# The signs of the adjacency columns, transposed by TensorE or by transfers from SBUF to SBUF

## The chip, the core and the metric

One NeuronCore of a Trainium2 chip runs the whole program. TensorE (PE) multiplies and transposes, VectorE (DVE) and GpSimd (POOL) do elementwise work, ScalarE (ACT) does activations, and SyncE (SP) issues all transfers of this kernel. Each engine works through its own queue in order and waits on semaphores. The metric is the device time of one execution in microseconds (us); lower is better.

## The reference

The inputs are x, 8 x 2048 x 256 in float32, and adj, 8 x 2048 x 2048 in int32, which holds 0 or 1 (a 1 in one place of 256). The layer is a graph attention block:

```
h       = relu(layernorm(x))
allowed = (adj > 0) | (transpose(adj) > 0) | eye
q, k, v = heads(h @ Wqkv.T + bqkv)                  # 8 heads of 32
attn    = softmax(where(allowed, q.k / sqrt(32), -inf))
h1      = layernorm(h + (attn @ v) @ Wo.T + bo)
out     = x + layernorm(h1 + relu(h1 @ W1.T + b1) @ W2.T + b2)
```

What matters here is `allowed`: it joins adj with its own transpose, so for each tile of the mask the kernel needs one tile of adj as it lies (the rows) and one tile transposed (the columns).

## The kernel before, in words

**Units and steps.** The work is cut into 32 units n = 0 to 31, each one batch b and 512 queries (T = 512). A unit has 32 steps: two groups of four heads, and in each group 16 tiles of 128 keys. In a step PE makes the scores of four heads (`scores`, L807, a 128x512 PSUM slot each), ACT takes their exponential in place (L1119), DVE multiplies them by the mask into `probs` (`masked_step`, L1214), and POOL adds the probs of two steps (`pair`, L1514), so that PE has fewer denominators to sum (L820); PE multiplies the probs by V (L837). The score of a head in step s waits until DVE has masked the same head of step s - 1.

**What runs between the steps.** While unit n is in attention, the engines also do the output projection and the MLP of unit n - 1 (`post`), its last normalisation (`final`), the first layer and the Q, K, V of chunk n + 4 (`prep`), and the mask of unit n + 1. Each of these is cut into pieces, and the tables `PE_AT`, `ACT_AT`, `DVE_AT`, `POOL_AT` and `SP_AT` give the place of each piece: a key is the piece, the value the step and the phase of the step (PE: after the first two scores, after the last two, at the end; ACT and DVE: after the first half or the second; POOL: the pair of steps and a phase; SP: the step alone, as an order only). The tables are written out in the kernel; nothing is decided at run time. Unit 0 has tables of its own (`..._FIRST`), and what goes ahead of it stands in `..._START`.

**The mask.** The mask of a unit is made in eight pieces p of 2 x 128 keys and 512 queries. For piece p:

- SP loads `adj_cols` (`load_cols`, L546, 512 KB) when the piece before has been signed, and `adj_rows` (`load_rows`, L552, 512 KB) when the mask piece before has been made. There is one buffer of each.
- ACT writes the sign of the columns (`sign`, L989) as one byte each, two keys side by side in a 16-bit word: `sign_words`, 128 x 512 words, the first half of the buffer `cols_sign`. It waits for the load and until PE has transposed the piece before.
- PE transposes the words (`mask_transposes`, L753, pieces M0 to M7): four transposes of 128 x 128 words into one of two PSUM banks. The banks are shared in turn with every other piece of PE that is not attention; a bank is taken when its last user has been drained.
- Where the diagonal lies in the rows (two of the eight pieces), POOL sets it first (`mark_diagonal`, L1459).
- DVE makes the mask (`mask_piece`, L1195): one instruction over 128 x 1024, out = max(rows > 0, transposed signs), one byte each, with the rows from SBUF and the signs from the PSUM bank. Then it waits for its own result, and only then raises `mask_made`:

```
use.wait_filled(dve)
...
dve.scalar_tensor_tensor(out=mask[:, at:at + PK, :], in0=adj_rows[:], scalar=0.0,
                         in1=use.turned_signs(), op0=ALU.is_gt, op1=ALU.max).then_inc(use.drained, 1)
dve.wait_ge(use.drained, use.uses_before + 1)
dve.sem_inc(mask_made, 1)
```

**What waits for it.** The first masked step of unit n + 1 waits for all eight pieces. The next load of rows waits for `mask_made`. PE's next user of the bank waits for its drain.

**One more instruction that the prediction uses.** `scale_context` (L1238, two per unit) multiplies `ctxT` by `rden` on DVE, 128 x 512 in float32; both lie in SBUF. `post` adds a PSUM bank and `y` (L1264, two per unit, 128 x 512 in float32), one of each memory. `inverse_deviation` (L1449) is a tiny power on POOL, one each for x, y and z.

Of the kernel before, what the change touches and what calls it, by code (L numbers as in the profile page):

```python
# [12 lines left out]
F8 = mybir.dt.float8e4  # L13
ALU = mybir.AluOpType
# [34 lines left out]

PE_AT = {"T0": (0, 2), "T1": (0, 2), "Q0a": (2, 0), "Q0b": (2, 0), "Q1a": (2, 1), "Q1b": (2, 1), "M0": (3, 1),
# [9 lines left out]

ACT_AT = {"sign0": (1, 0), "T0": (1, 1), "z_eps": (1, 1), "T1": (1, 1), "copy1": (1, 1), "Q0": (2, 0),
# [6 lines left out]

DVE_AT = {"zs3": (1, 0), "z_agg": (1, 0), "turn1": (1, 1), "recip1": (2, 0), "M0": (3, 0), "scale1": (3, 1),
# [4 lines left out]

POOL_AT = {"z_pow": (0, 0), "diag0": (0, 1), "zg": (1, 2), "diag1": (2, 1), "zo": (2, 2), "y_pow": (3, 2),
# [3 lines left out]

SP_AT = {"vg1": 0, "rows0": 0, "q1": 0, "cols1": 1, "k1_0": 1, "k1_1": 1, "k1_2": 1, "rows1": 2, "cols2": 7,
# [3 lines left out]

# [73 lines left out]
class Parts:  # L160
# [15 lines left out]
    def piece(self, tag):  # L176

        if tag[0] in "TQKVN":
            return self.prep is not None
        if tag[0] == "M":  # L180
            return self.mask is not None
        return self.post is not None


def gnn_layer(nc, x, adj, wqkvT, bqkv, woT, bo, g1, b1n, w1T, b1, w2T, b2, g2, b2n, out):
# [56 lines left out]
    with stack:  # L242
# [43 lines left out]
        adj_cols = sb("adj_cols", [P, TJ, PK * P], I32)  # L286


        cols_sign = sb("cols_sign", [P, TJ, PK * P], BF16)
        sign_words = cols_sign[:].rearrange("p j c -> p (j c)")[:, 0:T]  # L290
        sign_bytes = sign_words.bitcast(F8).rearrange("p (j c k) -> p j k c", k=PK, c=P)

        xh = sb("xh", [P, TJ, D], F32)
        y = sb("y", [P, TJ, D], F32)
# [79 lines left out]
        rows_marked = sem("rows_marked")  # L374
        cols_loaded = sem("cols_loaded")
        cols_signed = sem("cols_signed")
        mask_made = sem("mask_made")

        q_loaded = [sem(f"q_loaded{g}") for g in range(G)]
# [47 lines left out]

        N_QKV = 2
        N_WEIGHTS = 12

        def wait(eng, semaphore, value):
            if value > 0:
# [106 lines left out]
        def _(sp):  # L539
# [3 lines left out]
            def load_cols(k, p):  # L543
# [2 lines left out]
                sp.dma_start(adj_cols[:], adj[b, q * T:(q + 1) * T, p * PK * P:(p + 1) * PK * P]  # L546
                             .rearrange("(j p) t -> p j t", p=P)).then_inc(cols_loaded, 16)

            def load_rows(k, p):
                wait(sp, mask_made, k * PIECES + p)  # L550
                b, q = divmod(k, QT)
                sp.dma_start(adj_rows[:], adj[b, p * PK * P:(p + 1) * PK * P, q * T:(q + 1) * T]  # L552
                             .rearrange("(k p) t -> p k t", p=P)).then_inc(rows_loaded, 16)
# [81 lines left out]
            for u in units:  # L635
                n = u.n
                b, q = divmod(n, QT)
                for i in range(STEPS):
                    for tag in u.at(SP_STEPS, i):
# [23 lines left out]
                        elif tag == "cols0":  # L663
                            if u.mask is not None and u.mask + 1 < UNITS:
                                load_cols(u.mask + 1, 0)
                        elif name[:4] == "rows" and u.mask is not None:
                            load_rows(of(tag, u.mask)[1], int(name[4]))
                        elif name[:4] == "cols" and u.mask is not None:
# [312 lines left out]
        def _(act):  # L981
            def sign(k, p):
                act.wait_ge(cols_loaded, 16 * (k * PIECES + p + 1))
                if k or p:
                    (mask_bank(k, p - 1) if p else mask_bank(k - 1, PIECES - 1)).wait_filled(act)
                else:
                    act.wait_ge(half_made, 1)

# [190 lines left out]
        def _(dve):  # L1179
# [5 lines left out]
                a.then_inc(aggregated, 1)  # L1185

            def mask_piece(k, p):
                use = mask_bank(k, p)
                use.wait_filled(dve)
                if p // 2 == k % QT:  # L1190
                    dve.wait_ge(rows_marked, 2 * k + p % 2 + 1)
                else:
                    dve.wait_ge(rows_loaded, 16 * (k * PIECES + p + 1))
                at = (k % 2) * KT + p * PK
                dve.scalar_tensor_tensor(out=mask[:, at:at + PK, :], in0=adj_rows[:], scalar=0.0,  # L1195
                                         in1=use.turned_signs(), op0=ALU.is_gt, op1=ALU.max).then_inc(use.drained, 1)
                dve.wait_ge(use.drained, use.uses_before + 1)
                dve.sem_inc(mask_made, 1)

            def masked_step(n, i, half):  # L1200
                s = n * STEPS + i
# [419 lines left out]
```

## Time and profile before

| | |
|---|---|
| median of 3 runs | 4100.52 us (4096.72 to 4103.6) |
| the profiled execution | 4098.75 us |
| its span | 4097.0 us |
| PE busy | 3895.6 us, 95% |
| POOL busy | 3443.8 us, 84% |
| DVE busy | 3291.3 us, 80% |
| ACT busy | 3074.8 us, 75% |
| DMA queues, share of 16 engines | 42.8% |

Busy is the time in which an engine had an instruction in hand. The ends of matmuls are modelled, so PE's share is an upper bound. A group of instructions is named by line, engine, operation, what it writes and reads, and its count; then come the busy time in us, the mean of one in ns, and the idle time before them with what ended it. PEld is the weight load of PE, which runs beside its matmuls.

### The profile page before, as it was taken

The page shows a single profiled execution, that of the slowest core. Times are in us where ns is not written, and L with a number is a line of the kernel's source. Part 1 is how long each engine was busy: PE and PEld are TensorE (multiplying, and loading weights), DVE is VectorE, ACT ScalarE, POOL GpSimd, SP SyncE. Part 2 cuts the span into 40 slices and gives each one's busy share as a digit, 9 for nine tenths or more (in the row PEclk, how much of TensorE's full clock was granted, in tenths as well). Part 3 has the DMA queues.
Part 4 walks back from the last instruction along what each step waited for, and adds up shares of the span by engine and source line. Part 5 has one row for each costly group of instructions (what it writes and reads, how often), then busy time and mean ns, then how long its engine had stood idle before and what let it go on. Part 6 is the DMA issues. An engine that isn't in the chain of part 4 may idle for free.

```text
span 4097.0 us, 62795 instructions
## 1 busy us (share of the span) xinstructions
PE 3895.6 (95%) x22148; PEld 1673.4 (41%) x22148; DVE 3291.3 (80%) x5620; ACT 3074.8 (75%) x5698; POOL 3443.8 (84%) x1737
## 2 busy tenths in 40 slices
PE   6799999999999999999999999999999999999996
PEld 3234444344444444444344444344444434333333
DVE  3578888888888888888888888888888888887873
ACT  5677777877777877777877777777777887676762
POOL 3589888889888888888889888888988889887785
PEclk9999999999999999999999999999999999999998
DMA  7644355343543446334454335544364433523200
GB/s 218 197 138 124 98 165 150 124 129 119 157 132 124 129 135 172 108 121 125 146 167 124 104 118 150 163 126 129 107 166 137 129 122 118 154 88 98 88 21 16
DMA packets 441947, 526.03 MB, mean 128 GB/s; under 512 B 22305, under 2 KB 352033, under 8 KB 441633
## 3 DMA queue, kind: packets, MB, share of 16 engines
q1 hardware_dynamic: 441632, 522.02, 42.8%
q8 instruction: 176, 2.88, 0.3%
q14 instruction: 139, 1.13, 0.1%
HBM read 404.50 MB, written 117.44 MB: 127 GB/s over the span
## 4 chain that ended last, share of the span: by engine, by line
PE 66%; DVE 15%; ACT 9%; issue 4%; DMA 2%; POOL 2%; SPq 1%; DVEq 0%; POOLq 0%; ACTq 0%
PE ctx_ps L837 20%; PE slot L807 15%; DVE probs L1214 12%; PE bank L877 10%; PE den_ps L820 8%; ACT slot L1119 6%; PE bank L773 4%; PE bank L868 3%; PE bank L781 2%; DVE mask L1195 2%; PE bank L851 2%; ACT cols_sign L989 1%; DMA adj_cols<-in_adj 1%; POOL pairs L1514 1%; PE bank L753 1%
## 5 line engine op out<-in xcount | busy, mean ns | idle before, releaser
L1214 DVE TENSOR_TENSOR probs<-slot,mask 128x512 f32<-128x512 f32 x4096 | 2568.7, 682 | 656.9 <-ACT slot L1119 620.7
L1514 POOL TENSOR_TENSOR pairs<-probs 128x1024 f32<-128x1024 f32 x1024 | 2418.3, 2377 | 448.4 <-DVE probs L1214 436.8
L1119 ACT ACTIVATE slot<-slot 128x512 f32<-128x512 f32 x4096 | 2156.7, 586 | 814.9 <-PE slot L807 808.6
L807 PE MATMUL slot<-q_stack,k_stack 128*128 128x512 f16 x4096 | 1230.4, 383 | 96.5 <-DVE probs L1214 88.3
L837 PE MATMUL ctx_ps<-probs,v_sb 128*32 128x512 f32 x8192 | 993.7, 603 | 0.0
L807 PEld LDWEIGHTS slot<-q_stack,k_stack 128*128 128x128 f16 x4096 | 356.4, 97 | 1115.3 <-DVE probs L1214 704.8
L868 PE MATMUL bank<-yT,w_sb 128*128 128x512 f32 x1024 | 510.1, 602 | 9.5 <-ACT yT L1068 1.2
L877 PE MATMUL bank<-w_sb,mlp 128*128 128x256 f32 x2048 | 495.3, 383 | 0.6 <-DVE mask L1195 0.4
L820 PE MATMUL den_ps<-pairs,ones 128*32 128x512 f32 x3584 | 463.0, 595 | 5.0 <-POOL pairs L1514 5.0
L877 PEld LDWEIGHTS bank<-w_sb,mlp 128*128 128x128 f32 x2048 | 382.0, 190 | 99.2 <-issue 26.5
L837 PEld LDWEIGHTS ctx_ps<-probs,v_sb 128*32 128x32 f32 x8192 | 217.1, 109 | 450.4 <-issue 351.9
L1195 DVE SCALAR_TENSOR_TENSOR mask<-adj_rows,bank 128x1024 uint8<-128x1024 int32 x256 | 309.7, 1210 | 33.2 <-PE bank L753 19.5
L989 ACT ACTIVATE cols_sign<-adj_cols,minus_half 128x1024 fp8e4<-128x1024 int32 x256 | 296.7, 1159 | 20.0 <-DMA adj_cols<-in_adj 19.9
L1521 POOL TENSOR_TENSOR pairs<-pairs 128x1024 f32<-128x1024 f32 x128 | 300.3, 2370 | 0.0
L773 PE MATMUL bank<-mlp,wqkv_sb 128*128 128x512 f32 x496 | 250.1, 611 | 14.9 <-ACT mlp L1011 7.5
L868 PEld LDWEIGHTS bank<-yT,w_sb 128*128 128x128 f32 x1024 | 188.5, 191 | 138.8 <-issue 80.9
L820 PEld LDWEIGHTS den_ps<-pairs,ones 128*32 128x32 f32 x3584 | 116.3, 111 | 277.5 <-issue 265.0
L1077 ACT ACTIVATE mlp<-bank,mlp_bias 128x512 f32<-128x512 f32 x256 | 178.2, 696 | 12.4 <-PE bank L868 12.2
L851 PE MATMUL bank<-wo_sb,ctxT 128*128 128x256 f32 x512 | 127.8, 384 | 4.9 <-DVE ctxT L1238 4.9
L781 PE MATMUL bank<-wqkv_sb,mlp 128*128 128x256 f32 x496 | 123.5, 384 | 5.9 <-DVE mask L1195 5.4
L773 PEld LDWEIGHTS bank<-mlp,wqkv_sb 128*128 128x128 f32 x496 | 96.3, 196 | 79.5 <-issue 40.0
L1020 ACT ACTIVATE mlp<-bank,qk_bias 128x512 f32<-128x512 f32 x128 | 88.7, 693 | 44.0 <-PE bank L773 43.7
(105 smaller groups left out, 2341.1 us busy)
## 6 DMA issues: line engine op xcount, KB each, us to landing
adj_cols<-in_adj SPq DMA_DIRECT2D x256, 512.0 KB, 3.6
adj_rows<-in_adj SPq DMA_DIRECT2D x256, 512.0 KB, 4.7
qk_dram<-mlp SPq DMA_DIRECT2D x64, 512.0 KB, 4.3
q_stack<-qk_dram SPq DMA_DIRECT2D x256, 128.0 KB, 4.2
k_stack<-qk_dram SPq DMA_DIRECT2D x56, 512.0 KB, 7.7
yT<-in_x SPq DMA_DIRECT2D x33, 512.0 KB, 3.9
qk_dram<-mlp SPq DMA_DIRECT2D x64, 256.0 KB, 2.5
y<-h_dram SPq DMA_DIRECT2D x32, 512.0 KB, 5.4
```

The costliest lines, as they stand in the source:

```text
L773: mm = pe.matmul(use.tile[:], wqkv_sb[:, k, o * D + g * P:o * D + (g + 1) * P], place.hT[:, k, :], start=(k == 0), stop=(k == KD - 1))
L807: pe.matmul(slots[half][:, e, :], k_stack[:, h, kt * P:(kt + 1) * P], q_stack[:, h, :], start=True, stop=True).then_inc(scored, 1)
L820: mm = pe.matmul(den_ps[DH * j:DH * (j + 1), :], ones[:, 0:DH], pairs[:, m % 2, j, :], start=(k == begin), stop=(k == end - 1))
L837: mm = pe.matmul(ctx_ps[DH * j:DH * (j + 1), :], v_sb[:, kt, DH * h:DH * (h + 1)], probs[:, s % PR, j, :], start=(kt == 0), stop=(kt == KT ...
L868: mm = pe.matmul(use.tile[:], w1_sb[:, k, c * P:(c + 1) * P], yT[:, k, :], start=(k == 0), stop=(k == KD - 1))
L877: mm = pe.matmul(use.tile[:, 0:D], mlp[:, hidden(c), j * P:(j + 1) * P], w2_sb[:, c, :], start=(c == 0), stop=(c == FC - 1))
L989: act.activation(sign_bytes, adj_cols[:].rearrange("p j (k c) -> p j k c", c=P), ACT.Sign, bias=minus_half[:, 0:1], saturate=False).then_i ...
L1119: act.activation(slots[half][:, e, :], slots[half][:, e, :], ACT.Exp, scale=EXP_SCALE) \
L1195: dve.scalar_tensor_tensor(out=mask[:, at:at + PK, :], in0=adj_rows[:], scalar=0.0, in1=use.turned_signs(), op0=ALU.is_gt, op1=ALU.max).th ...
L1214: dve.tensor_tensor(probs[:, s % PR, j, :], slots[half][:, e, :], mask[:, at, :], ALU.mult) \
L1514: gp.tensor_tensor(pairs[:, m % 2, heads], probs[:, a, heads], probs[:, a + 1, heads], ALU.add) \
L1521: gp.tensor_tensor(pairs[:, 1, heads], pairs[:, 0, heads], pairs[:, 1, heads], ALU.add) \
```

## The change

From the third unit's mask on (k > 1, so for units 2 to 31), the words are transposed by a transfer. SP issues it (`turn_cols`) from `sign_words` to `turned_words`, which is the second half of `cols_sign`, 128 x 512 words to 128 x 512 words, with the transpose done on the way. It waits until the piece is signed and until DVE has made the mask piece before, which frees `turned_words`. ACT's sign then waits for the transfer of the piece before (`cols_turned`) and not for PE. DVE waits for `cols_turned`, reads the rows and the turned signs both from SBUF, and raises `mask_made` with the instruction itself. PE has no piece M left outside of the start and unit 0, so the banks have 8 users fewer in each unit. The masks of units 0 and 1 are made as before. All five tables `..._AT` are set anew; those of unit 0 stay.

```
+        turned_signs = turned_words.bitcast(F8).rearrange("p (t k) -> p k t", k=PK)
...
+            def turn_cols(k, p):
+                sp.wait_ge(cols_signed, k * PIECES + p + 1)
+                if k > 2 or p:
+                    sp.wait_ge(mask_made, k * PIECES + p)
+                sp.dma_start(turned_words.rearrange("p (j t) -> p j t", t=P), sign_words, transpose=True) \
+                    .then_inc(cols_turned, 16)
...
-                if k or p:
-                    (mask_bank(k, p - 1) if p else mask_bank(k - 1, PIECES - 1)).wait_filled(act)
+                g = k * PIECES + p
+                if g > TURNED:
+                    act.wait_ge(cols_turned, 16 * (g - TURNED))
+                elif g:
+                    mask_bank(*divmod(g - 1, PIECES)).wait_filled(act)
...
+                if k > 1:
+                    dve.wait_ge(cols_turned, 16 * (k * PIECES + p + 1 - TURNED))
...
+                if k > 1:
+                    dve.scalar_tensor_tensor(out=mask[:, at:at + PK, :], in0=adj_rows[:], scalar=0.0,
+                                             in1=turned_signs, op0=ALU.is_gt, op1=ALU.max).then_inc(mask_made, 1)
```

`TURNED` is 16, the pieces of the first two masks. The places of the mask's pieces in a unit, before and after:

| piece | 0 | 1 | 2 | 3 | 4 | 5 | 6 | 7 |
|---|---|---|---|---|---|---|---|---|
| sign (ACT), before | 1.0 | 4.1 | 7.1 | 13.1 | 18.0 | 20.1 | 25.1 | 28.0 |
| sign (ACT), after | 0.1 | 5.1 | 7.1 | 13.1 | 17.1 | 19.1 | 23.1 | 28.0 |
| M (PE), before | 3.1 | 7.1 | 11.0 | 14.1 | 19.0 | 22.0 | 26.2 | 30.1 |
| turn (SP, order only), after | 1 | 5 | 8 | 14 | 16 | 19 | 24 | 30 |
| M (DVE), before | 3.0 | 7.0 | 11.0 | 14.0 | 18.1 | 22.0 | 26.1 | 31.0 |
| M (DVE), after | 4.1 | 7.0 | 12.0 | 15.1 | 19.1 | 22.1 | 26.1 | 29.1 |

(4.1 is step 4, second half.) The other pieces move by a step or so at most places; none is added or dropped.

## Rows read from the trace of the kernel before

**Rows 1.** The page, busy time of each engine.

```profile
PE 3895.6 (95%) x22148; PEld 1673.4 (41%) x22148; DVE 3291.3 (80%) x5620; ACT 3074.8 (75%) x5698; POOL 3443.8 (84%) x1737
```

**Rows 2.** The page, chain that ended last, share of the span.

```profile
PE 66%; DVE 15%; ACT 9%; issue 4%; DMA 2%; POOL 2%; SPq 1%; DVEq 0%; POOLq 0%; ACTq 0%
PE ctx_ps L837 20%; PE slot L807 15%; DVE probs L1214 12%; PE bank L877 10%; PE den_ps L820 8%; ACT slot L1119 6%; PE bank L773 4%; PE bank L868 3%; PE bank L781 2%; DVE mask L1195 2%; PE bank L851 2%; ACT cols_sign L989 1%; DMA adj_cols<-in_adj 1%; POOL pairs L1514 1%; PE bank L753 1%
```

**Rows 3.** Windows of 500 us: busy by engine, clock, DMA share; the fourth.

```profile
2500.00:3000.00 500.00, 490.09 (x2823) 210.87 (x2816) 418.96 (x717) 390.13 (x725) 438.09 (x220) 1.00 0.45 134
```

**Rows 4.** Groups by line: busy, mean ns, idle before and its releasers.

```profile
L1514 POOL TENSOR_TENSOR pairs<-probs 128x1024 f32<-128x1024 f32 x1024 | 2418.3, 2377 | 448.4 <-DVE probs L1214 436.8 <-PE den_ps L820 2.5
L1195 DVE SCALAR_TENSOR_TENSOR mask<-adj_rows,bank 128x1024 uint8<-128x1024 int32 x256 | 309.7, 1210 | 33.2 <-PE bank L753 19.5 <-POOL adj_rows L1459 8.4 <-DMA adj_rows<-in_adj 5.2
L989 ACT ACTIVATE cols_sign<-adj_cols,minus_half 128x1024 fp8e4<-128x1024 int32 x256 | 296.7, 1159 | 20.0 <-DMA adj_cols<-in_adj 19.9
L753 PE MATMUL bank<-ident,cols_sign 128*128 128x128 bf16 x1024 | 100.6, 221 | 21.9 <-POOL ident L1530 13.1 <-ACT mlp L1020 2.9 <-ACT cols_sign L989 1.9
```

**Rows 5.** Line 1195: who waited for it (us, times).

```profile
  PE bank L773: 10.5, 5
  PE bank L781: 9.1, 4
  PE bank L766: 2.7, 1
```

**Rows 6.** Waits: who waited for whom, us in total, times, longest.

```profile
PEld slot L807 <- DVE probs L1214: 704.8, 1397, 2.6
```

**Rows 7.** Lines 1238, 1264 and 1449: min/median/max ns, first and last start.

```profile
L1238 DVE TENSOR_TENSOR ctxT<-ctxT,rden x64: 680/1872/2482, 178.4 to 4029.9; 128x512 f32<-128x512 f32 x64
L1264 DVE TENSOR_TENSOR y<-bank,y x64: 677/686/694, 256.6 to 4038.1; 128x512 f32<-128x512 f32 x64
L1449 POOL TENSOR_TENSOR x_rstd<-x_var_eps,minus_half x32: 1017/1465/1476, 13.0 to 3374.0; 128x4 f32<-128x4 f32 x32
L1449 POOL TENSOR_TENSOR y_rstd<-y_var_eps,minus_half x32: 1010/1020/1042, 265.3 to 4041.0; 128x4 f32<-128x4 f32 x32
```

**Rows 8.** Timeline of DVE: start us, us, instructions merged, idle before.

```profile
2026.06 1.89 DVE L1238 TENSOR_TENSOR ctxT<-ctxT,rden 128x512 f32<-128x512 f32 x1
...
2029.06 1.21 DVE L1195 SCALAR_TENSOR_TENSOR mask<-adj_rows,bank 128x1024 uint8<-128x1024 int32 x1
2030.41 3.68 DVE L1214 TENSOR_TENSOR probs<-slot,mask 128x512 f32<-128x512 f32 x6
```

**Rows 9.** Timeline of POOL in the same stretch.

```profile
2025.02 2.37 POOL L1514 TENSOR_TENSOR pairs<-probs 128x1024 f32<-128x1024 f32 x1 [1.83 <-DVE probs L1214]
2027.35 1.46 POOL L1449 TENSOR_TENSOR x_rstd<-x_var_eps,minus_half 128x4 f32<-128x4 f32 x1
```

**Rows 10.** Chain that ended last, in order of time: start, us, what.

```profile
2015.28 0.40 PE bank L753 x4
2044.38 0.22 PE bank L753 x4
```

**Rows 11.** DMA issues: count, KB each, median us to landing.

```profile
adj_cols<-in_adj SPq DMA_DIRECT2D x256, 512.0 KB, 3.6
q_stack<-qk_dram SPq DMA_DIRECT2D x256, 128.0 KB, 4.2
k_stack<-qk_dram SPq DMA_DIRECT2D x56, 512.0 KB, 7.7
qk_dram<-mlp SPq DMA_DIRECT2D x64, 256.0 KB, 2.5
```

**Rows 12.** Waits of SP's queue: us in total, times, longest.

```profile
SPq L546 <- ACT cols_sign L989: 1056.6, 182, 10.2
```

**Rows 13.** Timeline of SP: start us, us, one load's issue.

```profile
2040.94 0.39 SPq L546 DMA_DIRECT2D adj_cols<-in_adj  x1
```

More of the change, by code:

```diff
@@ L42 @@
 QUADS = {"pool": (5, 6), "dve": ()}
-PE_AT = {"T0": (0, 2), "T1": (0, 2), "Q0a": (2, 0), "Q0b": (2, 0), "Q1a": (2, 1), "Q1b": (2, 1), "M0": (3, 1),
[9 rows of a table removed]
-ACT_AT = {"sign0": (1, 0), "T0": (1, 1), "z_eps": (1, 1), "T1": (1, 1), "copy1": (1, 1), "Q0": (2, 0),
[6 rows of a table removed]
-DVE_AT = {"zs3": (1, 0), "z_agg": (1, 0), "turn1": (1, 1), "recip1": (2, 0), "M0": (3, 0), "scale1": (3, 1),
[4 rows of a table removed]
-POOL_AT = {"z_pow": (0, 0), "diag0": (0, 1), "zg": (1, 2), "diag1": (2, 1), "zo": (2, 2), "y_pow": (3, 2),
[3 rows of a table removed]
-SP_AT = {"vg1": 0, "rows0": 0, "q1": 0, "cols1": 1, "k1_0": 1, "k1_1": 1, "k1_2": 1, "rows1": 2, "cols2": 7,
[3 rows of a table removed]
+PE_AT = {"T0": (0, 1), "T1": (0, 2), "Q0a": (1, 2), "Q0b": (2, 0), "Q1a": (2, 2), "Q1b": (2, 2), "K0a": (4, 1),
[8 rows of a table added]
+ACT_AT = {"T0": (0, 1), "sign0": (0, 1), "T1": (1, 1), "z_eps": (1, 1), "copy1": (1, 1), "Q0": (2, 1),
[6 rows of a table added]
+DVE_AT = {"zs3": (0, 1), "z_agg": (1, 0), "turn1": (1, 1), "recip1": (2, 1), "scale1": (3, 1), "M0": (4, 1),
[4 rows of a table added]
+POOL_AT = {"diag0": (0, 0), "z_pow": (0, 1), "zg": (2, 0), "zo": (2, 1), "diag1": (2, 1), "low_Q": (2, 2),
[3 rows of a table added]
+SP_AT = {"rows0": 0, "q1": 0, "k1_0": 0, "k1_1": 0, "k1_2": 0, "vg1": 1, "turn0": 1, "cols1": 2, "rows1": 2,
[5 rows of a table added]
 PE_FIRST = {"T0.2": (0, 2), "T1.2": (0, 2), "N.1": (0, 2), "K0a.2": (1, 0), "K0b.2": (1, 1), "K1a.2": (1, 1),
@@ L180, in piece @@
         if tag[0] == "M":
-            return self.mask is not None
+            return True
         return self.post is not None
@@ L289, in gnn_layer @@
         cols_sign = sb("cols_sign", [P, TJ, PK * P], BF16)
-        sign_words = cols_sign[:].rearrange("p j c -> p (j c)")[:, 0:T]
+        sign_words, turned_words = (cols_sign[:].rearrange("p j c -> p (j c)")[:, i * T:(i + 1) * T] for i in range(2))
         sign_bytes = sign_words.bitcast(F8).rearrange("p (j c k) -> p j k c", k=PK, c=P)
+        turned_signs = turned_words.bitcast(F8).rearrange("p (t k) -> p k t", k=PK)
         xh = sb("xh", [P, TJ, D], F32)
@@ L376, in gnn_layer @@
         cols_signed = sem("cols_signed")
+        cols_turned = sem("cols_turned")
         mask_made = sem("mask_made")
@@ L429, in gnn_layer @@
         N_WEIGHTS = 12
+        TURNED = 2 * PIECES
         def wait(eng, semaphore, value):
@@ L665, in _ @@
                                 load_cols(u.mask + 1, 0)
+                        elif name[:4] == "turn" and u.mask is not None:
+                            turn_cols(u.mask, int(name[4]))
                         elif name[:4] == "rows" and u.mask is not None:
@@ L1187, in mask_piece @@
             def mask_piece(k, p):
-                use = mask_bank(k, p)
-                use.wait_filled(dve)
+                if k > 1:
+                    dve.wait_ge(cols_turned, 16 * (k * PIECES + p + 1 - TURNED))
+                else:
+                    use = mask_bank(k, p)
+                    use.wait_filled(dve)
                 if p // 2 == k % QT:
@@ L1194, in mask_piece @@
                 at = (k % 2) * KT + p * PK
[L1195 to L1198, printed above, removed]
+                if k > 1:
+                    dve.scalar_tensor_tensor(out=mask[:, at:at + PK, :], in0=adj_rows[:], scalar=0.0,
+                                             in1=turned_signs, op0=ALU.is_gt, op1=ALU.max).then_inc(mask_made, 1)
+                else:
+                    dve.scalar_tensor_tensor(out=mask[:, at:at + PK, :], in0=adj_rows[:], scalar=0.0,
+                                             in1=use.turned_signs(), op0=ALU.is_gt, op1=ALU.max) \
+                        .then_inc(use.drained, 1)
+                    dve.wait_ge(use.drained, use.uses_before + 1)
+                    dve.sem_inc(mask_made, 1)
             def masked_step(n, i, half):
```

51 rows, old and new, of tables (ACT_AT, DVE_AT, PE_AT, POOL_AT) are left out of this document.

## The prediction

> **What bounds the kernel now.** I read the busy times first [rows 1]: PE has an instruction in hand for 95% of the span, but POOL for 84% and DVE for 80%. In the steady part the numbers are tighter: in a window of 500 us PE is busy for 490, POOL for 438.1 (88%), DVE for 419.0 (84%), at the full clock (2.4 GHz) [rows 3]. So this is no kernel of one bound: four engines are coupled step by step, since a score waits for the masked probs of the step before. The chain of waits says how often each is what the end waits for: PE 66%, DVE 15%, ACT 9%, POOL 2% [rows 2]. Then I read the groups that the change touches [rows 4]. The transposes are 100.6 us of PE, of which the chain holds 1% of the span, 41 us. The mask on DVE is 309.7 us, of which the chain holds 2%, 80 us: a quarter of a mask's time is paid. Last I looked for the nearest thing to the new form of the mask, an instruction of DVE with both inputs in SBUF, and found that it costs more than its work; that is the heart of this forecast.
>
> 240 of the 256 pieces change (30 of 32 units). The profiled execution took 4098.75 us, 1.8 us under the median of 4100.52, so I add the sum to 4098.75 and 1.8 at the end. What can be told from no change here is about 0.2%, 8 us.
>
> **1. PE loses four transposes a piece.** Busy: 100.6 x 240/256 = 94 us. That is an upper bound, as ends are modelled; on the chain four cost 0.22 to 0.40 us [rows 10], and the share of the chain is 41 x 240/256 = 38 us, the lower one. The rest lies beside waits of PE for other engines. I take 38.
>
> **2. The banks have fewer users.** The next user of a bank waited for the mask to drain it: 10.5 + 9.1 + 2.7 = 22 us of idle PE [rows 5], times 240/256, 21 us. These are gone, and so are PE's waits before L753 other than the 13.1 us at the start, 8.8 us at most [rows 4]. Bounds 0 and 30; I take 21. Late next would be the same bank's other drains, which the new places may bring closer.
>
> **3. DVE no longer waits for its own mask.** The mask at 2029.06 takes 1.21, but the next instruction starts at 2030.41, 1.35 later. The six after it run in 3.68, so 0.60 from start to start where one takes 0.68: they overlap by 0.08 [rows 8]. Without the wait the next would start 1.13 after the mask: 0.22 us less, 240 times, 53 us of DVE.
>
> **4. The mask reads twice from SBUF, beside POOL.** Two instructions of DVE have one size, 128x512 in float32. L1264 reads a bank and SBUF and takes 677 to 694 ns, 64 times. L1238 reads SBUF twice and takes 680 at least, 1872 in the median, 2482 at most [rows 7]. In the timeline the slow one starts at 2026.06 and ends at 2027.95; POOL's pair runs until 2025.02 + 2.37 = 2027.39 [rows 8, 9]. So it stood still until POOL was done, and then needed 0.56. POOL's next instruction, a tiny power, began at 2027.35 and took 1.46 where the same for y takes 1.02 [rows 7, 9]: now POOL stood still, for 0.44. Each of the two holds off the other for a whole instruction.
>
> The Trainium skill says this in SBUF - State Buffer, "Who interferes with whom": a DVE instruction with two SBUF inputs contends with a GpSimd instruction that reads SBUF, and the later one blocks. By that rule the mask of before, with one input in PSUM, is free of it, and its 1186 to 1224 ns bear that out; the mask of after is not.
>
> The price: POOL is inside an instruction for 88% of the time [rows 3], mostly one of 2.377 us [rows 4], so the mean wait is 0.88 x 2.377 / 2 = 1.05 us, less the 0.12 by which a blocked one is shorter after its wait (0.56 against 0.68): 0.93 us. Bounds: 0 (if the new places all fall in POOL's gaps; the fastest L1238 is such a one) and 1.8 us (the slowest). The mean of L1238, 1311 less 680, gives 0.63. I take 0.93, as eight places a unit average over POOL's phases better than two. That is 223 us of DVE, less the 53 of step 3: 170 us more, 0.71 a mask.
>
> What of it is paid? At least the quarter of a mask's time that the chain holds now. At most all. 1397 of the 4096 score loads, a third, already wait for DVE with no slack [rows 6], and a stop of up to 2.4 us outlasts what slack the others have, so it is above a third; DVE's idle time behind a mask gives some back. I take 45%: 77 us. Bounds: 0.25 x (0 - 53) = -13, and 223 - 53 = 170.
>
> **5. POOL stands still too.** When a mask has waited for POOL, it holds off POOL's next instruction for 1.0 to 1.1 us, if that one is ready, some 4 times in 5: 240 x 0.8 x 1.05 = 200 us, and POOL goes from 88% to about 93% of the steady part. The chain holds 2% of POOL now; nearest to it I take 5% of 200, 10 us. Bounds 0 and 60 (as often on the chain as DVE will be).
>
> **6. The transfer itself.** SP issues one more per piece: about 0.39 us [rows 13], 8 a unit, 3 us of 122 (L1238 starts at 178.4 and 4029.9, 31.5 units apart [rows 7]); SP spends 1056.6 us waiting on the sign alone [rows 12], so the issue costs nothing. The wait of `turn_cols` holds back what follows it in SP's queue; mostly that is the next load of columns, which waits for the same sign anyway. The landing counts. A transfer of 128 KB takes 4.2 us (four issued together), one of 256 KB 2.5 [rows 11]; no transposing one is in this trace. The places leave, from sign to mask, 1.5 steps at pieces 1 and 7, and two or more elsewhere: 1.5 x 122/32 = 5.7 us, less the sign's 1.16 [rows 4], 4.6 us. So 4.2 is just hidden: I take 0. Its bounds: 0 below; above, a transfer as late as the 7.7 us of a K load [rows 11] makes pieces 1 and 7 wait 3.1 us and pieces 3 and 4 (two steps, 6.5 us) 1.2: 30 x (6.2 + 2.4) = 258 us of DVE, half of it paid.
>
> The Trainium skill (VectorE: DVE Perf Modes, "The three transpose paths") gives 1309 ns for a 128x128 transpose by a transfer; four of them would be an estimated 5.2 us. By that page pieces 1 and 7 would be late by 0.6 us, 36 us of DVE and some 16 in the sum. No run so far shows it.
>
> **7. ACT and the rest.** The sign is the same; it waits for the transfer of the piece before and not for PE. Signs lie at least two steps apart (7.6 us), so this ends in time if the transfer takes under 6.5. The moved pieces I price at 0, with bounds of 20 us either way: a place changes what waits, not the work.
>
> **The sum.** -38 - 21 + 77 + 10 + 0 = +28 us. 4098.75 + 28 = 4127; with 1.8, 4128 us, 0.7% slower.
>
> **The rivals.**
>
> A, faster: the blocking exists but falls on slack. With eight pieces fewer the tables may put the masks where POOL waits (it idles 12% of the steady part) and DVE is ahead. Then step 4 is paid at its lowest share: 0.25 x 170 = 43, or less than nothing where the gaps are hit, -13; step 1 gives up to 94 as PE with 95% is closest to full. In the middle: -38 - 28 (half of what is left of step 1's 94) - 21 + 15 (between 43 and -13) + 5 (POOL) = -67, 4034 us with the 1.8. For it: PE's 66% of the chain against DVE's 15%. Against it: POOL is inside an instruction for seven eighths of the time.
>
> B, clearly slower: the transfer is late. This is one mechanism: DVE takes its queue in order, so a mask that waits for its words holds back the probs behind it and with them PE's scores. It decides from 4.6 us on. At 7 us, pieces 1 and 7 are 2.4 late and 3 and 4 are 0.5 late, 174 us of DVE, half paid, 87 on top of the sum: 4215 us. For it: SP's queue is one, and the turned words go behind loads of 512 KB. Against it: those of 128 and 256 KB land in 2.5 to 4.2 now.
>
> C, no change within 8 us: gains and losses cancel; between the forecast and A, 4100 us.
>
> **How the numbers follow.** Forecast (slower by 0.2 to 1.8%): 40%. B: 17%. A: 31%. C: 12%. So faster 0.31, same 0.12, slower 0.57. The likeliest case's own range is 4108 to 4175, from the paid share of step 4 between 33% and 70%. The range to hold 8 of 10 takes in the nearer two thirds of A and half of B: 4022 to 4215.
>
> **What would show it.** Step 1: L753 has 64 instructions in place of 1024, and PE's busy time is lower by 90 us. Step 3: the next instruction starts right behind the mask. Step 4: L1195's kind of mask has a mean near 2.1 us and a spread from 1.2 to 3.6, and DVE's busy time rises by some 200 us; if its mean stays at 1.2, my forecast is wrong and A is right. Step 5: POOL's pairs have a mean of about 2.5 and some at 3.4. Step 6: the median landing of the turned words, under 4.6 us, and few waits of DVE for them; if it is over 6, B. The forecast is also wrong, with its steps right, if DVE's stops are seen but PE's idle time before the scores has not grown.

## The result, and the profile after

The changed kernel takes 4191.19 us (4188.25 to 4197.64), the one before 4101.33 in the same runs: 1.0221 times as long, 95% interval 1.0209 to 1.0233, 90 us slower. The forecast was slower by 28 us: the sign was right and the time lies inside the stated range, but the size is off by a factor of three, so the sum failed. Times of other kernels below are medians, and each ratio is to the kernel before on the same chip, with its 95% interval.

The page of the changed kernel: busy times, then the chain that ended last [rows 1, 2], then three groups [rows 4].

```profile
PE 3864.5 (92%) x21188; PEld 1621.1 (39%) x21188; DVE 3549.7 (85%) x5620; ACT 3093.0 (74%) x5698; POOL 3620.0 (86%) x1737
...
PE 33%; POOL 26%; DVE 22%; issue 10%; ACT 7%; DVEq 0%; DMA 0%; POOLq 0%; SPq 0%; ACTq 0%
POOL pairs L1540 17%; DVE probs L1240 16%; PE ctx_ps L852 10%; PE slot L822 7%; PE den_ps L835 5%; DVE mask L1217 5%; PE bank L892 5%; PE bank L883 4%; ACT slot L1137 4%; POOL pairs L1547 4%; PE bank L788 2%; POOL mlp L1500 2%; POOL z L1524 1%; POOL z L1528 1%; ACT y L1074 1%
...
L1540 POOL TENSOR_TENSOR pairs<-probs 128x1024 f32<-128x1024 f32 x1024 | 2548.9, 2509 | 433.9 <-DVE probs L1240 424.6
...
L1217 DVE SCALAR_TENSOR_TENSOR mask<-adj_rows,cols_sign 128x1024 uint8<-128x1024 int32 x240 | 606.2, 2526 | 0.0
```

The mask takes 2526 ns in place of 1210, POOL's pairs 2509 in place of 2377, and PE's share of the chain has halved, while POOL's went from 2% to 26%. DVE never stood idle for want of turned words (the 0.0 at the end). The lines of the mask, the transfer and the transposes that are left, with min/median/max in ns, and the landing of the transfers:

```profile
L1217 DVE SCALAR_TENSOR_TENSOR mask<-adj_rows,cols_sign x240: 1204/2426/3404, 251.5 to 3992.7; 128x1024 uint8<-128x1024 int32 x120
...
L559 SPq DMA_TRANSPOSE cols_sign<-cols_sign x240: 1188/1190/4325, 236.8 to 3987.2; - x120
...
L768 PE MATMUL bank<-ident,cols_sign x64: 216/219/314, 13.5 to 218.8; 128*128 128x128 bf16 x64
...
DMA to landing us min/median/max: 2.4/3.9/7.5
```

The same window as [rows 3] shows PE with 472 us of 500, DVE with 443 and POOL with 449, in place of 490, 419 and 438:

```profile
2500.00:3000.00 500.00, 472.22 (x2607) 199.45 (x2606) 443.33 (x693) 384.07 (x709) 448.99 (x215) 1.00 0.50 138
```

And this is how long the scores' weight loads wait for DVE, in place of the 704.8 us of [rows 6]:

```profile
PEld slot L822 <- DVE probs L1240: 920.9, 1625, 1.9
```

PE lost work and gained idle time: it waits longer for the masked probs.

In what follows, a hold is what [rows 8, 9] showed: of two instructions, one on DVE with both inputs in SBUF and one on GpSimd, the later stands still until the earlier has ended. One mask in the timeline shows how the mask comes to stand still. DVE first, then POOL:

```profile
2070.28 2.48 DVE L1240 TENSOR_TENSOR probs<-slot,mask 128x512 f32<-128x512 f32 x4 [0.68 <-ACT slot L1137]
2072.69 2.42 DVE L1217 SCALAR_TENSOR_TENSOR mask<-adj_rows,cols_sign 128x1024 uint8<-128x1024 int32 x1
2075.03 2.47 DVE L1240 TENSOR_TENSOR probs<-slot,mask 128x512 f32<-128x512 f32 x4
```

```profile
2071.65 5.67 POOL L1540 TENSOR_TENSOR pairs<-probs 128x1024 f32<-128x1024 f32 x2 [2.40 <-DVE probs L1240]
```

POOL's pair of the first two heads starts at 2071.65, when DVE has masked these two. DVE masks the other two and comes to the mask 1.04 us later, at 2072.69, when POOL has 1.3 us of its 2.37 left. That is 2.42 for the mask instead of 1.2, and then the second pair is held: 5.67 for two, where two take 4.7. The phase is no chance, as it repeats from unit to unit: this piece, number 4, takes 2416 to 2431 ns in all 30 units. Of the 240 masks, 234 start while POOL is inside an instruction. The means of pieces 1 to 7 lie between 2.35 and 2.66 us; piece 0 meets another instruction of POOL (on `z`) and has 3.24.

### The profile page after: what moved, and what is told of

It reads as the page before. It is cut to its first block, busy times and chain, and to the rows that moved or that the text cites. A ratio compares the mean times of both kernels' runs of the same rounds, so it can differ in the third digit from the quotient of the medians.

```text
span 4195.8 us, 60874 instructions
## 1 busy us (share of the span) xinstructions
PE 3864.5 (92%) x21188; PEld 1621.1 (39%) x21188; DVE 3549.7 (85%) x5620; ACT 3093.0 (74%) x5698; POOL 3620.0 (86%) x1737
## 2 busy tenths in 40 slices
DMA packets 572504, 557.44 MB, mean 133 GB/s; under 512 B 152864, under 2 KB 482592, under 8 KB 572192
## 4 chain that ended last, share of the span: by engine, by line
PE 33%; POOL 26%; DVE 22%; issue 10%; ACT 7%; DVEq 0%; DMA 0%; POOLq 0%; SPq 0%; ACTq 0%
POOL pairs L1540 17%; DVE probs L1240 16%; PE ctx_ps L852 10%; PE slot L822 7%; PE den_ps L835 5%; DVE mask L1217 5%; PE bank L892 5%; PE bank L883 4%; ACT slot L1137 4%; POOL pairs L1547 4%; PE bank L788 2%; POOL mlp L1500 2%; POOL z L1524 1%; POOL z L1528 1%; ACT y L1074 1%
## 5 line engine op out<-in xcount | busy, mean ns | idle before, releaser
L1540 POOL TENSOR_TENSOR pairs<-probs 128x1024 f32<-128x1024 f32 x1024 | 2548.9, 2509 | 433.9 <-DVE probs L1240 424.6
L1217 DVE SCALAR_TENSOR_TENSOR mask<-adj_rows,cols_sign 128x1024 uint8<-128x1024 int32 x240 | 606.2, 2526 | 0.0
L883 PE MATMUL bank<-yT,w_sb 128*128 128x512 f32 x1024 | 484.8, 597 | 4.8 <-ACT yT L1086 1.2
L1547 POOL TENSOR_TENSOR pairs<-pairs 128x1024 f32<-128x1024 f32 x128 | 316.6, 2496 | 0.0
L788 PE MATMUL bank<-mlp,wqkv_sb 128*128 128x512 f32 x496 | 252.3, 615 | 14.1 <-ACT mlp L1029 7.1
L866 PEld LDWEIGHTS bank<-wo_sb,ctxT 128*128 128x128 f32 x512 | 98.8, 194 | 34.5 <-issue 22.8
```

The source lines that it names most:

```text
L788: mm = pe.matmul(use.tile[:], wqkv_sb[:, k, o * D + g * P:o * D + (g + 1) * P], place.hT[:, k, :], start=(k == 0), stop=(k == KD - 1))
L883: mm = pe.matmul(use.tile[:], w1_sb[:, k, c * P:(c + 1) * P], yT[:, k, :], start=(k == 0), stop=(k == KD - 1))
L1540: gp.tensor_tensor(pairs[:, m % 2, heads], probs[:, a, heads], probs[:, a + 1, heads], ALU.add) \
L1547: gp.tensor_tensor(pairs[:, 1, heads], pairs[:, 0, heads], pairs[:, 1, heads], ALU.add) \
```

## The experiments

The theories: (1) the hold between the mask and GpSimd is the loss, paid as DVE's time (1a) or as GpSimd's (1b); (2) the transfers or the new places are the loss; (3) PE's saved work is worth nothing. A share "paid" is the rise of the kernel's time over the time that was added to an engine.

**The hold alone, put into the kernel before.**

```
+        spare_words = cols_sign[:].rearrange("p j c -> p (j c)")[:, T:2 * T]     # memset to 0 once
...
+                signs = spare_signs if k > 1 else use.turned_signs()
```

> The kernel before, with PE's transposes, its waits and its places as they are; only the mask instruction of units 2 to 31 takes its second input from a constant buffer of zeros in SBUF instead of from the PSUM bank (so the mask holds the rows alone). Theory 1 (the two SBUF inputs of the mask and GpSimd hold each other off, and that is the whole loss): mask mean 2.1 to 2.6 us in place of 1.21, pairs mean about 2.5 in place of 2.38, and the time rises by more than the change itself did, as nothing is gained back on PE: 4200 to 4290 us. Theory 2 (the loss comes from the transfers or from the new places): mask mean 1.2, time within 10 us of 4101; or a longer mask that falls on slack, 4101 to 4130.

Measured: 4253.85 us, 1.0373 (1.0356 to 1.039), +153. Nothing but the place of one operand differs (the mask leaves out the columns). The group of its page:

```profile
L1199 DVE SCALAR_TENSOR_TENSOR mask<-adj_rows,cols_sign 128x1024 uint8<-128x1024 int32 x240 | 474.5, 1977 | 19.1 <-PE bank L756 15.0
```

So the hold exists at the old places too, but it is shorter there: 0.77 us a mask, against 1.32 in the changed kernel. 1977 less 1210 ns is 184 us of DVE in 240 masks, and the kernel is 153 us slower, 83% of it. Part of that rise may come another way than through DVE's queue; the halves below come back to it.

**DVE's time alone, the same kernel.** The mask instruction is run twice from the bank, the first into a spare buffer.

```
+                if k > 1:
+                    dve.scalar_tensor_tensor(out=spare_signs, in0=adj_rows[:], scalar=0.0,
+                                             in1=use.turned_signs(), op0=ALU.is_gt, op1=ALU.max)
```

> The kernel before, with the mask instruction of units 2 to 31 run twice, both times with the signs from the PSUM bank (the first writes a spare buffer). DVE is longer by about 1.13 us a mask, 271 us in all, as with a mask that waits for GpSimd, but GpSimd is never held off. Theory 1a (only DVE's added time is paid): the rise is near that of the mask from SBUF, 80 to 130% of it. Theory 1b (GpSimd's standing still is what is paid, since the chain of the changed kernel runs through its pairs for 17%): the rise is at most 60% of it. Theory 2: within 15 us of 4101.

Measured: 4294.9 us, 1.0473 (1.0455 to 1.049), +194. DVE's busy time is 3548.8 us, 257 more, so 75% is paid, and POOL's pairs stay at 2377 ns. So DVE's time is paid without any hold of GpSimd, though PE was busy 95%; that is 1a, as far as a mask that also frees its bank 1.2 us later can show it.

**No transpose at all.** The masks of units 2 to 31 have no piece M on PE, and DVE waits for ACT's sign in its place. Two attempts had a mask that still met GpSimd; a third had not. The mask of the first attempt, which leaves out the columns:

```
-                                         in1=use.turned_signs(), op0=ALU.is_gt, op1=ALU.max).then_inc(use.drained, 1)
+                    dve.tensor_scalar(mask[:, at:at + PK, :], adj_rows[:], 0.0, 0.0, ALU.is_gt, ALU.max) \
+                        .then_inc(mask_made, 1)
```

> The kernel before, at its own places, without any transpose of the signs in units 2 to 31: no TensorE pieces M, no transfers, no bank used, and the mask made from the rows alone by an instruction with one SBUF input, which raises its semaphore itself (the mask leaves out the transposed columns). It is what the change could gain if nothing of it cost anything. The prediction's steps 1 to 3 expect -38 - 21 and a quarter to a half of 53 us less: 4015 to 4035 us. A rival: with the other engines as loaded as they are, PE's lost work is worth nothing: 4085 to 4105. If the mask instruction takes about 0.6 us and not 1.2, it runs in another mode and the gain is an upper bound.

> As the kernel without any transpose of the signs at the places of before (e3_no_turn), whose mask instruction took 671 ns at its fastest and up to 2918, so it too waited for GpSimd; here it covers 511 of the 512 queries, which should keep it in the plain mode (about 1.2 us, free of GpSimd). The mask leaves out the transposed columns and the last query. Theory 1 (steps 1 to 3 of the prediction hold, -38 - 21 and part of 53): 4010 to 4040 us. Theory 3 (PE's work is worth nothing here, only DVE's time is paid: 72% of the 271 us of the doubled mask were): 0.72 x 53 = 38 us less, about 4063. If it stays at 4090 to 4105 neither holds.

Measured: 4097.73 us, 0.9996 (0.9986 to 1.0006), and with 511 queries 4119.91 us, 1.0042 (1.0028 to 1.0057). The first lands in the range of its rival (4085 to 4105), the second in none of its ranges, and neither tells why, because the instruction was not the one I wanted. It takes 671 and 675 ns at its fastest, but 2918 and 2916 at most, and the pairs are held (2456 and 2448 ns), so these tell of yet another instruction that meets GpSimd, not of the gain. With 511 queries:

```profile
L1201 DVE TENSOR_SCALAR mask<-adj_rows x240: 675/1308/2916, 245.8 to 3927.6; 128x1022 uint8<-128x1022 int32 x120
```

The Trainium skill (VectorE: DVE Perf Modes, "Mode 2x_2P") has a one-source operation between SBUF places read through both ports when the outermost dimension is even; that was 2 with 512 and with 511 queries. Both traces agree: at their fastest the two take a little over half of the 1210 ns of the mask with two inputs.

The clean one:

```
+                    dve.tensor_reduce(mask[:, at, :], adj_rows[:].rearrange("p k t -> p t k"), AX.X, ALU.max)
```

> The kernel before at its own places, without any transpose of the signs in units 2 to 31, as before; the mask is now a reduction over pairs of rows (1024 elements read from SBUF once, half of the mask written, the columns left out), which should take about 1.2 us and leave GpSimd alone; the instruction itself raises the semaphore. With 511 queries the earlier try still ran at 675 ns and still met GpSimd, so this is the clean one. Theory 1 (steps 1 to 3 of the prediction): 4010 to 4045 us. Theory 3 (PE's work is worth nothing, DVE's 53 us at 72% are): about 4063. If it lands at 4090 or more, the gain of the change is nothing at these places.

Measured: 4064.63 us, 0.991 (0.9895 to 0.9925), -36; the reduction takes 1217 to 1275 ns and the pairs are at 2376. This is what steps 1 to 3 are worth together at the old places. It is the value that theory 3 named, 4063, by way of DVE's own wait; the next run prices that wait by itself.

**Step 3 alone.**

```
-                dve.wait_ge(use.drained, use.uses_before + 1)
-                dve.sem_inc(mask_made, 1)
...
-                wait(sp, mask_made, k * PIECES + p)
+                if k or p:
+                    mask_bank(*divmod(k * PIECES + p - 1, PIECES)).wait_drained(sp)
```

> The kernel before, whole and with its output, but DVE does not wait for its own mask: the load of rows and the first masked step wait on the banks' drains instead. Step 3 of the prediction: the next instruction of DVE starts 0.22 us earlier, 256 times, 56 us of DVE. Paid at 25 to 50%: 14 to 28 us less, 4073 to 4088. Paid at 72%, as the doubled mask's time was: 4061. If nothing of it is paid: 4101.

Measured: 4079.45 us, 0.9948 (0.9934 to 0.9961), -22, as step 3 at 45% had it (24). If the two gains add up, what is left for steps 1 and 2 is 4079 - 4065 = 15 us, give or take 8 by the two intervals, where the prediction had 59. So theory 3 is near, but not all of it.

**The changed kernel with less of the hold, and without it.**

> The changed kernel, with its transfers, its waits for them and its places, but the mask of units 2 to 31 is made from the rows alone, 511 of 512 queries, with one SBUF input (so the transposed columns are left out). Only the hold between the mask and GpSimd is taken away. Theory 1 (that hold is the whole loss): 4000 to 4060 us, the same as without any transpose at the old places, within 20. Theory 2 (transfers or places cost as well): 4100 us or more.

> The changed kernel with its transfers, waits and places, and the mask of units 2 to 31 as that same reduction (1.2 us, free of GpSimd; the columns left out). The mask that still met GpSimd at 1976 ns in place of 2526 gave 4080. Theory 1 (the hold between mask and GpSimd is the whole loss, and grows steadily with its length): 1.3 us less a mask and no hold on the pairs, 3960 to 4030 us. Theory 2 (a remainder belongs to transfers or places): 4060 us or more.

The first replaces the mask by the one-source instruction that still meets GpSimd (mean 1976 ns in place of 2526): 4080.05 us, 0.9945 (0.9928 to 0.9961), between the two expectations. The second, with the reduction, is free of it: 4006.8 us, 0.9769 (0.9754 to 0.9784). Its mask and its chain:

```profile
L1217 DVE TENSOR_REDUCE mask<-adj_rows 128x512 uint8<-128x1024 int32 x240 | 296.1, 1234 | 0.0
```

```profile
PE 69%; DVE 13%; ACT 8%; issue 4%; POOL 2%; DMA 0%; DVEq 0%; SPq 0%; POOLq 0%; ACTq 0%
```

With the hold gone POOL falls from 26% to 2% of the chain. So the hold costs 4191 - 4007 = 184 us at the new places, more than the whole loss, and all the rest of the change gains 94. No kernel with the whole mask has this gain; the reduction leaves out the columns.

**The transfers beside the kernel before.** Each is issued and waited for by ACT's next sign; nobody reads them.

```
+                sp.dma_start(spare_words.rearrange("p (j t) -> p j t", t=P), sign_words, transpose=True) \
+                    .then_inc(cols_turned, 16)
```

> The kernel before, all of it, and beside it the 240 transfers of the changed kernel: SP issues each when the piece is signed, they write a spare buffer that nobody reads, and ACT's next sign waits for them. Theory 1 (the transfers are hidden): within 8 us of 4101. Theory 2 (the transfers cost, by their issue of 1.19 us each on SP, by the queue, or by ACT's wait): 4115 us or more.

Measured: 4101.11 us, 0.9996 (0.9986 to 1.0006). They are hidden, with a median of 3.4 us to landing, and step 6 holds. Theory 2 falls for the transfers at the old places, and the 0.0 of idle DVE before the masks of the changed kernel says the same at the new ones.

**DVE's time alone, at the new places.** The kernel with the free mask (4006.8), and the reduction run twice:

```
+                    dve.tensor_reduce(mask[:, at + 1, :], adj_rows[:].rearrange("p k t -> p t k"), AX.X, ALU.max)
```

> The changed kernel with the free mask (a reduction, 1.23 us, columns left out: 4007 us), and that reduction run twice in each of the 240 pieces: DVE is longer by about 1.15 us a piece, 276 us, nearly what the hold adds (2526 less 1210 ns, 316 us), but GpSimd is never held off. Theory 1a (what the changed kernel loses is DVE's time): the rise is 276/316 of 184 us, 161: 4150 to 4185. Theory 1b (GpSimd's hold, 160 us of it, is what is paid, since GpSimd is 26% of the chain of the changed kernel): 4040 to 4110.

Measured: 4149.22 us, 1.0123 (1.0107 to 1.014): +142, just under the range of theory 1a (4150 to 4185) and far above that of 1b. The page:

```profile
PE 3859.7 (93%) x21188; PEld 1620.7 (39%) x21188; DVE 3552.0 (86%) x5860; ACT 3087.3 (74%) x5698; POOL 3442.1 (83%) x1737
```

Counted by instructions, DVE got 277 us more (240 times 1236 ns less an overlap of 0.08), of which 51% is paid; counted by the pages, 3552.0 - 3291.7 = 260 us, 55%. This kernel and the changed one make a pair: the places are the same, DVE is busy for 3552.0 and 3549.7 us, and what differs is GpSimd, which is busy for 178 us more in the changed one, where the masks hold it (3620.0 against 3442.1). The changed one is 42 us slower. So of the hold's 184 us, 142 go with DVE's time alone, by the pages; by the masks' own time, (2526 - 1234) x 240 = 310 us at 51%, it would be 159. The other 25 to 42 may be GpSimd's, or a longer stop may cost more than in proportion; no run parts these two.

**Which of the two standing still is paid.** The mask from SBUF for half of the pieces: 0, 1, 2 and 6, where DVE stands still little and holds GpSimd much; then for the other half, 3, 4, 5 and 7, where it is the other way round.

> The kernel before with the second input of the mask from SBUF (zeros) in pieces 0, 1, 2 and 6 alone, those that met GpSimd least when all eight did (mean 1.61 us, 0.40 more than alone, 48 us of DVE in 120 masks; GpSimd then waits for them instead). Theory 1a (only DVE's own standing still is paid, at 83%): +40 us, 4141. Theory 1b (GpSimd's hold is paid as well; each of the pieces holds it about 0.7 us): +60 to +80.

> The same for pieces 3, 4, 5 and 7 (mean 2.35 us when all eight did, 1.14 more, 137 us of DVE). Theory 1a: +114 us, 4215. Theory 1b: +75 to +95, as the eight together gave +153. Theory 4 (the two halves don't add up, because a hold shifts the phase of what follows): the sum of the two rises is off 153 by over 30.

```profile
L1199 DVE SCALAR_TENSOR_TENSOR mask<-adj_rows,cols_sign 128x1024 uint8<-128x1024 int32 x120 | 194.3, 1619 | 6.1 <-DMA adj_rows<-in_adj 6.0
...
L1520 POOL TENSOR_TENSOR pairs<-probs 128x1024 f32<-128x1024 f32 x1024 | 2526.4, 2485 | 389.6 <-DVE probs L1218 380.0
```

(the first half), and the second half:

```profile
L1199 DVE SCALAR_TENSOR_TENSOR mask<-adj_rows,cols_sign 128x1024 uint8<-128x1024 int32 x120 | 317.2, 2643 | 14.9 <-PE bank L756 14.9
...
L1520 POOL TENSOR_TENSOR pairs<-probs 128x1024 f32<-128x1024 f32 x1024 | 2452.1, 2409 | 567.9 <-DVE probs L1218 556.1
```

| pieces from SBUF | DVE more | pairs held, more | PE idle for a mask's bank, more | time |
|---|---|---|---|---|
| 0, 1, 2, 6 | (1619 - 1210) x 120 = 49 us | (2485 - 2377) x 1024 = 111 us | 8 us | 4142.51, +42 |
| 3, 4, 5, 7 | (2643 - 1210) x 120 = 172 us | (2409 - 2377) x 1024 = 33 us | 82 us | 4258.78, +159 |
| all | 184 us | (2534 - 2377) x 1024 = 161 us | 61 us | 4253.85, +153 |

Their ratios are 1.0106 (1.0089 to 1.0123) and 1.0391 (1.0374 to 1.0409). The first is what theory 1a expected (4141), the second lies above all that was expected of it (4215 at most). The time follows DVE's column (83 to 92% of it) and not GpSimd's: 111 us of held pairs go with +42, 33 with +159. So at the old places 1b is not the main cause.

The fourth column is another way in which a hold can cost time, though. At the old places a held mask also drains its PSUM bank late, and PE's next piece waits for that. Two lines of the second half, whose like come to under 1 us in all in the kernel before once its start is over:

```profile
PE bank L871 <- DVE mask L1199: 47.3, 30, 2.0
...
PE bank L880 <- DVE mask L1199: 35.5, 26, 2.3
```

The doubled mask has 63 us more of this as well. The changed kernel has none of it, since its masks use no bank. If all of it were paid, which no run shows, DVE's own time would be paid at 50% with all pieces and 51% with the doubled mask, as at the new places; and the two halves together would then give 0.42 us for one of DVE and 0.12 us for one of held pairs. By this estimate GpSimd's part at the old places lies between nothing and an eighth of what it is held.

The halves don't add up to the whole (201 against 153), as the last theory had it: four holds are longer when the other four are gone (2643 ns, against 2.35 us for the same pieces when all eight are held). That a hold moves the phase of what follows would explain it, and was not tested by itself.

**The masks moved into GpSimd's gaps.** The changed kernel, with other places of M on DVE (M6 and M7 moved too, to 25.1 and 30.0):

```
-"M0": (4, 1) ... "M1": (7, 0) ... "M2": (12, 0) ... "M3": (15, 1) ... "M4": (19, 1) ... "M5": (22, 1)
+"M0": (5, 0) ... "M1": (7, 1) ... "M2": (13, 0) ... "M3": (16, 1) ... "M4": (19, 0) ... "M5": (23, 0)
```

> The changed kernel with DVE's mask pieces moved by at most one step and a half, to where GpSimd stood idle or near its end in the trace of the changed kernel (pieces 0 to 7 at 5.0, 7.1, 13.0, 16.1, 19.0, 23.0, 25.1, 30.0 in place of 4.1, 7.0, 12.0, 15.1, 19.1, 22.1, 26.1, 29.1). Theory 1: the mask's mean falls from 2526 ns towards 1.5 us and GpSimd's next instruction is held off in its place; if only DVE's time is paid, 0.72 x 240 x 1.0 = 170 us less, 4020 to 4070; if GpSimd's hold is paid too, 4080 to 4150. Theory 2: the mask gets shorter but the time stays at 4190.

Measured: 4249.03 us, 1.036 (1.0343 to 1.0377), a miss. The mask fell to 1754 ns, but the time rose by 58. Pieces 2, 4 and 5 fell to 1.22 to 1.24 us and piece 3 to 1.35; the other four still take 1.97 to 2.59. Its trace shows the pairs at 2560 ns, and masks that now wait for the rows and their marks (DVE is idle for 36 us before the mask, and not at all in the changed kernel). Which of the two weighs more was not tried. A gap in one trace is not a gap once the work has moved.

**The new places with TensorE's transposes.** First the pieces M put back, then with three of them earlier on DVE and without the own wait.

> The kernel before, method and all, at the places of the changed kernel (with TensorE's pieces M put back near the mask's places, where the queues allow it). Theory 1: the places alone cost little, 4080 to 4130 us. Theory 2 (the places are the loss): 4160 us or more.

> TensorE's transposes as in the kernel before, whole output, at the places of the changed kernel, without DVE's wait for its own mask; unlike the earlier try at those places (4804 us, 59 waits of up to 4.9 us of PE for a bank that a mask had not drained), the mask of pieces 0, 2 and 7 goes half a step to a step and a half earlier on DVE and piece 0 one phase earlier on PE. If the places were what the free mask gained (4065 to 4007), and PE's pieces fit in, 4020 to 4070 us, better than 4072. If the banks still jam: over 4150.

Measured: 4803.94 us, 1.1714 (1.1694 to 1.1733), and 4403.63 us, 1.074 (1.0722 to 1.0758): both jam. PE waits for a bank that a mask has not drained, in the first:

```profile
PEld bank L773 <- DVE mask L1195: 220.4, 59, 4.9
...
PEld bank L860 <- DVE mask L1195: 104.9, 30, 3.5
```

I set these places of M, so the two don't show that no set of places would do. They show that these places do not simply carry over to a kernel with the pieces M.

**A version that beats both.** The kernel before without the own wait, and the first scaling of the context one place later:

```
-          "recip0": (19, 1), "scale0": (21, 1), "M5": (22, 0)
+          "recip0": (19, 1), "scale0": (22, 1), "M5": (22, 0)
```

> The same, and the first scaling of the context moved from 21.1 to 22.1 on DVE, where GpSimd stood idle in the trace: in the kernel before it took 1.87 us in each unit as it met a pair of GpSimd, against 0.68 alone. DVE gains 1.2 us a unit, 38 us in all, GpSimd 0.4. Expected if DVE's time is what is paid: 15 to 30 us below the kernel without the own wait. Rival: the masks behind it in the queue shift and it gains nothing.

Measured: 4071.88 us, 0.9927 (0.9913 to 0.9941), with the whole output. L1238 has a mean of 730 ns in place of 1311. The step from 4079 is 8 us where I expected 15 to 30, and the two intervals overlap; the whole against the kernel before is clear.

## Why the prediction was wrong

The loss taken apart by medians: own wait -22 (4101 to 4079), PE's transposes and banks -15 (to 4065), new places with transfers -58 (to 4007), hold +184 (to 4191). These add up to 89 of the 90 us.

- **Steps 1 and 2** (PE loses transposes, banks have fewer users): 59 us forecast, 15 measured at the old places. Step 1 took the transposes at their full share of the chain, 38 us. But a chain passes through whichever engine came last, by however little, and what is taken from PE need not be gained. The doubled mask says how near DVE was: 75% of its added time was paid in a kernel whose chain had DVE at 15%. Step 2 was misread. Its 22 us of PE waiting for a mask's bank [rows 5] all lie in the first 260 us, among the masks of units 0 and 1, which the change leaves as they are; the rest of the run has 0.9 us. So they are still there after the change (with 2.8 more at L781):

```profile
PE bank L788 <- DVE mask L1220: 10.4, 5, 3.7
...
PE bank L796 <- DVE mask L1220: 9.1, 4, 3.7
```

- **Step 3** (own wait): 24 forecast, 22 measured. In the trace after, the next instruction starts before the mask's end: 2072.69 + 2.42 = 2075.11 against 2075.03.
- **Step 4** (the hold): the mechanism was right, both factors too small, and this is the term that made the sum wrong. Length: 0.93 us a mask, from POOL's busy share times half an instruction, as if the two met at random; measured 1.29 to 1.32 at the new places and 0.77 at the old. The places decide it. At pieces 3, 4 and 6 the mask comes about 1 us after DVE's own probs released POOL's pair from idle (75 of the 240 masks); at the others POOL is mostly in the middle of a run of instructions when the mask comes. The ctxT median in my own rows, 1872 against 680 [rows 7], was near that figure; I took it for the odd case. Share paid: 45% taken; at the new places 51 to 55% for DVE's time alone, 59% for the hold itself; at the old 75 to 92%, with the banks' part in it. Step 4 before the own wait is taken off was 100 us; measured 184, of which DVE's time alone is 142 to 159.
- **Step 5** (POOL stands still): forecast 200 us held, 10 paid. Measured 3620.0 - 3443.8 = 176 us of POOL in all, (2509 - 2377) x 1024 = 135 us of it on the pairs. At the new places 25 to 42 us may be its part, at the old, by the estimate above, at most an eighth of what is held.
- **Step 6** (the transfer): 4.2 us taken, 3.9 measured in the median; hidden, shown twice, by 0.0 idle before the masks and by the transfers alone. The issue is 1.19 us and not 0.39, and is hidden too. Rival B fell, and the 5.2 us worked out from four single blocks were too many.
- **Step 7** (the places): 0 forecast, with 20 us either way; measured -58, outside its bounds. It is the difference of two kernels that differ in places and transfers, and the transfers cost nothing. Why the new places gain was not tested; that the old ones had been set around eight pieces on PE and a bank is a guess.
- **The signs**: PE's busy time was to fall by 90 us and fell by 31; in the kernel with the free mask at the same places it is 3801.1 us, 94 less. Why the hold adds to PE's busy time stays open. DVE's busy time rose by 258 us, forecast some 200. The top of the likeliest range, 4175, does not follow from its own 70%, which gives 28 + 42 = 70 us and 4170.

The misses had both signs: 44 us too much gain in steps 1 and 2, 58 too little in step 7, some 74 too little loss in steps 4 and 5. That the time still fell inside the stated range is in part luck: misses of 176 us left 62 in the sum. The sign rests on the hold being found at all. Rival A's condition, masks in POOL's gaps, was met for three or four of the eight pieces, and that kernel was slower still, so A is not shown possible, and not ruled out.

The Trainium skill (SBUF - State Buffer, "Who interferes with whom") says of a DVE instruction with at most one SBUF input, outside the two-port modes, that it does not contend: the reduction with its 1217 to 1276 ns beside pairs of 2376 agrees. Its rule for two inputs agrees too: with the second operand in SBUF instead of PSUM, and nothing else changed, the mask went from 1210 to 1977 ns.

## What to carry to other kernels

Before an operand of a DVE instruction moves from PSUM to SBUF, look for what GpSimd does at that moment, and price the hold by where GpSimd stands when the instruction comes, place by place, not by GpSimd's busy share. The engine with most of the chain is not the one whose work is worth most: double one cheap instruction on each engine and see how much of it is paid (here 75% on DVE, while all of PE's transposes gave 15 us). Look at what the doubled instruction releases, too: here it also freed a bank later. And look at when in the run a wait happens before you count its end as a gain, as step 2 did not. When a change has a gain and a hidden cost, a kernel with the operand alone moved, and one with everything but that, tell both in two runs.

## What the runs showed of the hardware

- A transposing transfer of 128x512 words of 2 bytes from SBUF to SBUF: 1.19 us of SP's time to issue (a plain load 0.39 [rows 13]), 3.4 to 3.9 us median to landing, 8.9 at most. Packets under 512 B went from 22305 to 152864, and no compute engine waited for the turned words.
- The hold goes both ways within one pair of instructions: the mask 2.42 in place of 1.2, then the pair behind it about 1.0 longer.
- The one-source mask from int32 to one byte ran 1024 elements in 671 ns at its fastest and 2918 at its slowest, so the higher speed bought nothing here: 4098 and 4120 us against 4065 for the slower reduction that leaves GpSimd alone.
